# Second layer of a two-layer transformer block: the first key block of probabilities times v in three f32r passes, the scaling of the probabilities on ScalarE, and new orders of the units

## The diff under test

In the second layer only:

- v of the first key block is kept as high and low parts (`v0_high_done`, `v0_low_done`), and so is the transposed probability block of the first 128 keys (`probsT0_part`). The product of the two becomes three f32r passes. The second key block stays a plain f32 product.
- ScalarE's copy of the transposed probabilities writes the high part, and a new VectorE step, `low_probsT0`, subtracts it from the PSUM bank. `low_v0` does the same for v, once per unit.
- The scaling of the probabilities by the reciprocal of their sum moves from VectorE (`normalise`, which did both) to ScalarE (`scale_probs`). VectorE keeps the reciprocal (`inverse_sum`).
- The lists of steps of the second layer's units, and of the last unit of the first layer, have new orders on TensorE, VectorE, ScalarE and GpSimd.

```diff
+        probsT0_low = sb("probsT0_low", [2, T], F32R)
+        probsT0_part = [probsT_part[0][:, :, 0], probsT0_low]
...
@@ ScalarE
                 else:
-                    act.activation(dst[:, 0:T], ps_tr[h % 2][:, 0:T], ACT.Copy)
-                    last = act.activation(dst[:, T + P:2 * T], ps_tr[h % 2][:, T + P:2 * T], ACT.Copy)
-                last.then_inc(probsT_copied, 1)
+                    act.activation(probsT0_part[0][:, h % 2], ps_tr[h % 2][:, 0:T], ACT.Copy)
+                    act.activation(dst[:, T + P:2 * T], ps_tr[h % 2][:, T + P:2 * T],
+                                   ACT.Copy).then_inc(probsT0_high_done, 1)
...
+            def scale_probs(U, h):
+                act.wait_ge(inv_done, 4 * U + h + 1)
+                for t in range(NT):
+                    n = T if t else P
+                    last = act.activation(probs[:, h, t, 0:n], probs[:, h, t, 0:n], ACT.Copy, scale=inv_sum[:, h, t:t + 1])
+                last.then_inc(probs_done, 1)
...
+            def unit_2(U):
...
+                exp_head(U, 0, 1)
+                add_bias(V, 0, heads_v)
+                scale_probs(U, 0)
+                exp_head(U, 1, 1)
+                add_bias(V, 1, heads_v)
+                copy_probsT(U, 0, 1)
+                scale_probs(U, 1)
+                exp_head(U, 2, 1)
+                copy_probsT(U, 1, 1)
+                add_bias(V, 2, heads_v)
+                scale_probs(U, 2)
+                exp_head(U, 3, 1)
+                o_high(U, 0, 1, heads)
+                scale_probs(U, 3)
+                copy_probsT(U, 2, 1)
+                copy_probsT(U, 3, 1)
+                add_bias(V, 3, heads_v)
+                o_high(U, 1, 1, heads)
+                copy_v_2(U, 0, V)
+                copy_v_2(U, 1, V)
...
@@ VectorE
+            def low_probsT0(U, h):
+                dve.wait_ge(probsT0_high_done, 4 * (U - UL) + h + 1)
+                dve.tensor_tensor(probsT0_part[1][:, h % 2], ps_tr[h % 2][:, 0:T], probsT0_part[0][:, h % 2].bitcast(F32),
+                                  ALU.subtract).then_inc(probsT_copied, 1)
+
+            def low_v0(V):
+                dve.wait_ge(v0_high_done, V - UL + 1)
+                dve.tensor_tensor(v_part[1][:, 0], ps_proj[0][:], v_part[0][:, 0].bitcast(F32), ALU.subtract).then_inc(v0_low_done, 1)
+
+            def inverse_sum(U, h):
+                dve.wait_ge(exp_done, 4 * U + h + 1)
+                dve.reciprocal(inv_sum[:, h], row_sum[:, h]).then_inc(inv_done, 1)
...
@@ TensorE, probs_v
-                pe.matmul(ps_o[:, base:base + T], v[:, 0, h * D:(h + 1) * D], probsT[:, h % 2, 0], start=True, stop=(layer == 1))
+                if layer == 0:
+                    pe.matmul(ps_o[:, base:base + T], v[:, 0, h * D:(h + 1) * D], probsT[:, h % 2, 0], start=True, stop=False)
+                else:
+                    for n, (a, w) in enumerate(PASSES):
+                        pe.matmul(ps_o[:, base:base + T], v_part[a][:, 0, h * D:(h + 1) * D], probsT0_part[w][:, h % 2],
+                                  start=(n == 0), stop=(n == 2), skip_group_check=True)
...
@@ TensorE, unit_2
+                scores(U, 0, 1, (xT_copied, xT_count))
+                project(V, 0, nl, w_v)
+                scores(U, 1, 1)
+                scores(U, 2, 1)
+                project(V, 1, nl, w_v)
+                transpose_probs(U, 0, 1)
+                scores(U, 3, 1)
+                project(V, 2, nl, w_v)
+                transpose_probs(U, 1, 1)
+                probs_v(U, 0, 1)
+                project(V, 3, nl, w_v)
+                probs_v(U, 1, 1)
+                transpose_probs(U, 2, 1)
+                project(V, 4, nl, w_v)
+                transpose_probs(U, 3, 1)
+                out_project(U, 0, w_u)
+                probs_v(U, 2, 1)
+                probs_v(U, 3, 1)
+                out_project(U, 1, w_u)
+                project(V, 5, nl, w_v)
+                out_project(U, 2, w_u)
+                out_project(U, 3, w_u)
```

More of the change, by code:

```diff
@@ L186, in build @@
         v_copied = sem("v_copied")
+        v0_high_done = sem("v0_high_done")
+        v0_low_done = sem("v0_low_done")
+        probsT0_high_done = sem("probsT0_high_done")
         tr_done = sem("tr_done")
@@ L525, in unit_2_first @@
                 ln_power(ln + 1)
+                split_low(U)
                 start_y(b)
@@ L720, in copy_v, with copy_v_2 @@
                 act.activation(v[:, t], ps_proj[t][:], ACT.Copy).then_inc(v_copied, 1)
+            def copy_v_2(U, t, V):
+                act.wait_ge(proj_done, 6 * V + 5 + t)
+                if t == 0:
+                    act.wait_ge(pv_done, 4 * U + 4)
+                    act.activation(v_part[0][:, 0], ps_proj[0][:], ACT.Copy).then_inc(v0_high_done, 1)
+                else:
+                    act.activation(v[:, 1], ps_proj[1][:], ACT.Copy).then_inc(v_copied, 2)
+            def scale_probs(U, h):
[4 more added lines that the diff above has]
+                last.then_inc(probs_done, 1)
             def o_high(U, pair, layer, heads=0):
@@ L980, in unit_2 @@
                 exp_head(U, 0, 1)
+                add_bias(V, 0, heads_v)
+                scale_probs(U, 0)
                 exp_head(U, 1, 1)
-                add_bias(V, 0, heads_v)
                 add_bias(V, 1, heads_v)
                 copy_probsT(U, 0, 1)
+                scale_probs(U, 1)
                 exp_head(U, 2, 1)
                 copy_probsT(U, 1, 1)
+                add_bias(V, 2, heads_v)
+                scale_probs(U, 2)
                 exp_head(U, 3, 1)
-                add_bias(V, 2, heads_v)
                 o_high(U, 0, 1, heads)
-                add_bias(V, 3, heads_v)
+                scale_probs(U, 3)
                 copy_probsT(U, 2, 1)
                 copy_probsT(U, 3, 1)
+                add_bias(V, 3, heads_v)
                 o_high(U, 1, 1, heads)
-                copy_v(U, 0, V)
-                copy_v(U, 1, V)
+                copy_v_2(U, 0, V)
+                copy_v_2(U, 1, V)
             def unit_2_epilogue(U, n, b):
@@ L1001, in unit_2_epilogue @@
                 heads_v = first_head(act, V)
+                exp_head(U, 0, 1)
                 add_bias(V, 0, heads_v)
-                exp_head(U, 0, 1)
                 exp_head(U, 1, 1)
                 add_bias(V, 1, heads_v)
+                scale_probs(U, 0)
+                scale_probs(U, 1)
+                exp_head(U, 2, 1)
+                add_bias(V, 2, heads_v)
                 copy_probsT(U, 0, 1)
-                exp_head(U, 2, 1)
                 copy_probsT(U, 1, 1)
                 exp_head(U, 3, 1)
-                add_bias(V, 2, heads_v)
+                add_bias(V, 3, heads_v)
+                scale_probs(U, 2)
+                scale_probs(U, 3)
                 o_high(U, 0, 1, heads)
                 copy_probsT(U, 2, 1)
-                add_bias(V, 3, heads_v)
                 copy_probsT(U, 3, 1)
+                o_high(U, 1, 1, heads)
+                copy_v_2(U, 0, V)
                 xT_out(n, b, 1)
-                o_high(U, 1, 1, heads)
-                copy_v(U, 0, V)
-                copy_v(U, 1, V)
+                copy_v_2(U, 1, V)
             def unit_2_last(U, n, b):
@@ L1025, in unit_2_last @@
                 exp_head(U, 0, 1)
+                gate_exp_of(0)
                 exp_head(U, 1, 1)
+                scale_probs(U, 0)
+                scale_probs(U, 1)
+                exp_head(U, 2, 1)
                 copy_probsT(U, 0, 1)
-                gate_exp_of(0)
-                exp_head(U, 2, 1)
                 copy_probsT(U, 1, 1)
                 exp_head(U, 3, 1)
+                gate_exp_of(1)
+                scale_probs(U, 2)
+                scale_probs(U, 3)
                 o_high(U, 0, 1, heads)
                 copy_probsT(U, 2, 1)
-                gate_exp_of(1)
                 copy_probsT(U, 3, 1)
@@ L1641, in unit_1_last @@
                 epilogue_1_stats(b, 2)
+                normalise(U, 2, 0)
+                rotate_b(V, 0)
+                rotate_b(V, 1)
+                epilogue_1_mean(b, 2)
+                normalise(U, 3, 0)
                 rotate_sum(V, 0)
-                normalise(U, 3, 0)
-                epilogue_1_mean(b, 2)
                 o_low(U, 0, 0)
-                rotate_b(V, 1)
+                epilogue_1_out(b, 2)
                 rotate_a(V, 1)
                 rotate_a(V, 2)
-                epilogue_1_out(b, 2)
+                rotate_sum(V, 1)
+                rotate_a(V, 3)
                 rotate_b(V, 2)
                 rotate_b(V, 3)
-                rotate_a(V, 3)
                 o_low(U, 1, 0)
-                rotate_sum(V, 1)
                 rotate_sum(V, 2)
                 rotate_sum(V, 3)
+                low_v0(V)
                 add_y(U)
@@ L1664, in unit_2_first @@
                 epilogue_1_stats(b, 0)
+                epilogue_1_mean(b, 0)
+                inverse_sum(U, 0)
                 row_max(U, 1, 1)
-                epilogue_1_mean(b, 0)
-                normalise(U, 0, 1)
```

(127 more changed lines are left out.)

84 lines of the change are left out of this document (30 added, 54 removed).

## What the kernel has to compute

```python
q = q * cos + _rotate_half(q) * sin
k = k * cos + _rotate_half(k) * sin
scores = jnp.einsum('bhqd,bhkd->bhqk', q, k) / math.sqrt(HD)
causal = jnp.tril(jnp.ones((s, s), bool))
scores = jnp.where(causal[None, None], scores, jnp.finfo(jnp.float32).min)
probs = jax.nn.softmax(scores.astype(jnp.float32), axis=-1).astype(q.dtype)
out = jnp.einsum('bhqk,bhkd->bhqd', probs, v)
out = out.transpose(0, 2, 1, 3).reshape(b, s, H * HD)
return out @ wo + bo
```

## Where the time went without the edit

| | before |
|---|---|
| median of 3 runs | 1396.9 us (1396.48 to 1398.28) |
| the profiled execution's own time | 1397.0 us |
| its span in the trace | 1395.0 us |
| TensorE (PE) busy, share of the span | 1370.6 us, 98% |
| weight loads (PEld) | 1241.7 us, 89% |
| VectorE (DVE) | 1152.5 us, 83% |
| ScalarE (ACT) | 951.2 us, 68% |
| GpSimd (POOL) | 416.2 us, 30% |
| the chain that ended last, by engine | PE 91%, DVE 4%, ACT 2%, issue 2%, DMA 1% |

### Its profile

How to read it: one execution, slowest core, us unless ns; L and a number is a source line. 1 busy time by engine, 2 the same in 40 slices (tenths; PEclk the granted TensorE clock), 3 DMA queues, 4 the chain that set the end, 5 groups by cost and what they waited for, 6 DMA issues and landing times.

```text
span 1395.0 us, 33558 instructions
## 1 busy us (share of the span) xinstructions
PE 1370.6 (98%) x9299; PEld 1241.7 (89%) x9299; DVE 1152.5 (83%) x3151; ACT 951.2 (68%) x3348; POOL 416.2 (30%) x510
## 2 busy tenths in 40 slices
PE   8999999999999999999999999999999999999997
PEld 7888888888888888888889999999999999998896
DVE  7787787787777777878898888888888888888888
ACT  7677776776776776777766666666666665666884
POOL 4344333333333333565531111111111111111754
PEclk9999999999999999999999999999999999999999
DMA  4211111112112112222244444444444444442112
GB/s 151 91 61 67 54 68 67 53 64 71 53 60 75 53 60 83 76 83 83 83 129 136 135 126 129 130 135 133 131 135 135 131 130 132 115 114 73 31 38 69
DMA packets 77594, 130.59 MB, mean 94 GB/s; under 512 B 10961, under 2 KB 17393, under 8 KB 77553
## 3 DMA queue, kind: packets, MB, share of 16 engines
q1 hardware_dynamic: 77408, 130.00, 30.6%
q10 hardware_dynamic: 144, 0.07, 0.0%
HBM read 26.22 MB, written 4.19 MB: 22 GB/s over the span
## 4 chain that ended last, share of the span: by engine, by line
PE 91%; DVE 4%; ACT 2%; issue 2%; DMA 1%; SPq 0%; ACTq 0%; DVEq 0%; POOL 0%
PE ps_proj L1900 24%; PE ps_proj L1867 13%; PE ps_y L2005 12%; PE ps_tr L1963 7%; PE ps_s L1949 6%; PE ps_s L1945 6%; PE ps_o L1992 5%; PE ps_o L1976 5%; PE ps_tr L1917 4%; PE ps_o L1978 3%; PE ps_proj L2047 2%; PE ps_tr L2073 1%; DVE qkT_low L1124 1%; PE ps_s L2019 1%; PE ps_o L2073 1%
## 5 line engine op out<-in xcount | busy, mean ns | idle before, releaser
L1192 DVE TENSOR_SCALAR probs<-probs,inv_sum 128x256 f32<-128x256 f32 (+1 forms) x512 | 172.1, 378 | 9.1
L712 ACT ACTIVATE probs<-probs,neg_max 128x128 f32<-128x128 f32 (+1 forms) x256 | 114.1, 453 | 93.5 <-DVE neg_max L1181 93.4
L425 POOL CAST w_high<-w_stage (+1 forms) x64 | 40.0, 626 | 427.8 <-DMA w_stage<-in_weights 427.8
L1867 PE MATMUL ps_proj<-xq_high,w_high 128*128 128x256 f32 x512 | 156.9, 307 | 0.0
L2005 PE MATMUL ps_y<-w_high,oT_high 128*128 128x256 f32 (+1 forms) x512 | 149.5, 292 | 1.3 <-DVE oT_low L1204 0.6
L703 ACT ACTIVATE scratch<-ps_proj 128x128 f32<-128x128 f32 x504 | 132.7, 285 | 26.4 <-PE ps_proj L1900 26.4
L1867 PE MATMUL ps_proj<-xq_low,w_high 128*128 128x256 f32 x512 | 144.8, 283 | 0.0
L1867 PE MATMUL ps_proj<-xq_high,w_low 128*128 128x256 f32 x512 | 144.6, 282 | 0.0
L2005 PE MATMUL ps_y<-w_low,oT_high 128*128 128x256 f32 (+1 forms) x512 | 143.7, 281 | 0.0
L2005 PE MATMUL ps_y<-w_high,oT_low 128*128 128x256 f32 (+1 forms) x512 | 143.7, 281 | 0.0
L457 POOL TENSOR_TENSOR rstd_qk<-meansq,minus_half 128x4 f32<-128x4 f32 x128 | 134.8, 1053 | 10.0
(11 more groups left out here) (235 smaller groups left out, 4551.5 us busy)
## 6 DMA issues: line engine op xcount, KB each, us to landing
w_stage<-in_weights SPq DMA_DIRECT2D x64, 256.0 KB, 2.6
scratch<-rot_a SPq DMA_DIRECT2D x128, 128.0 KB, 2.3
base_sum<-rot_b SPq DMA_DIRECT2D x128, 128.0 KB, 2.3
xq_high<-xT_high SPq DMA_DIRECT2D x63, 256.0 KB, 2.3
xq_low<-xT_low SPq DMA_DIRECT2D x63, 256.0 KB, 2.4
xv_high<-xT_high SPq DMA_DIRECT2D x63, 256.0 KB, 2.3
xv_low<-xT_low SPq DMA_DIRECT2D x63, 256.0 KB, 2.4
res<-in_x SPq DMA_DIRECT2D x14, 256.0 KB, 2.8
```

Of the source, the lines that this page charges most:

```text
L712: last = act.activation(probs[:, h, t, 0:n], src, ACT.Exp, scale=1.0 if layer == 0 else -1.0, bias=neg_max[:, h, t:t + 1], accum_out=row_s ...
L1192: last = dve.tensor_scalar(probs[:, h, t, 0:n], probs[:, h, t, 0:n], inv_sum[:, h, t:t + 1], None, ALU.mult)
L1867: last = pe.matmul(ps_proj[i % 2][:, hh * T:(hh + 1) * T], w_part[w][:, lo:lo + D], xq_part[a][:, c], start=(hh == 0 and n == 0), stop=(n ...
```

## Timing with the edit

New time over old: 1.0212, so slower.

The changed kernel takes 1427.5 us (median of 4 runs, 1427.17 to 1427.73) against 1397.6 for the kernel before (4 runs): a ratio of 1.0212, with a 95% interval of 1.0199 to 1.0224. The change costs 30 us where I had forecast a gain of 9.

A forecast was written before the change was run, and what follows sets the result against it. The prediction took TensorE to bound the second layer: 1396.9 us minus 9.7 saved by the cheaper products is 1387.2, plus about one microsecond for waits in the first, last and epilogue units, giving 1388.2 us, range 1384 to 1400.

The forecast's parts named there:

- The saving on TensorE: Second layer, first key block: three f32r products replace one f32 product per head, 0.354 against 0.43 us, saving 9.7 us.
- The loads of VectorE and ScalarE: Per second-layer unit, VectorE goes from 15.6 to about 14.8 us and ScalarE from 11.4 to 14.1; both fit.
- The step that failed: Second layer: TensorE's new orders put work between most steps of a head's path, so nearly all of 9.7 us arrives.
- The way to the other side: ScalarE scales heads 2 and 3 late, TensorE waits 0.5 us per unit: costs 16 us, kernel 1403; slower 0.20.

## Afterwards

### Why the prediction was wrong

The prediction was 1388.2 us, with a range of 1384 to 1400; the kernel took 1427.5.

Here a unit is the work on one sequence and four heads, and a steady unit is one of the 23 in the middle of the second layer that all take the same time. A head's path is the chain of its steps from the exponential to the output projection, over ScalarE, VectorE and TensorE.

**The saving on TensorE: right.** This step was that three f32r passes in place of one f32 product save 9.7 us. With the three passes alone, on low operands that nobody computes, the steady unit fell from 17.90 to 17.59 us and the kernel took 1390.1 us against 1398.8, 8.7 less. The Trainium skill, "FP8 and Floating Point Precision", section "TensorE Precision Notes", counts four passes through the array for true FP32, which makes it four against three. The trace agrees in direction, with 0.43 against 0.35 us, a ratio of 0.82 where the passes alone would give 0.75.

**The loads of VectorE and ScalarE: right.** The prediction put VectorE at 14.8 us and ScalarE at 14.1 us of a unit. Measured were 80.25 and 74.51 us in 100, which is 15.0 and 14.0 us of the unit of 18.75. That both loads fit into a unit, as the prediction said, was true and did not help.

**The step that failed: that the new orders put enough of TensorE's work between the steps of a head, so that nearly all of the saving arrives.** For such waits its sum held about one microsecond in all. TensorE waits in every steady unit of the changed kernel. Its weight loads stand 0.43 us for the low part of head 1's probabilities, 0.49 for head 3's scaling and 0.36 for oT_low, and its work of 17.6 us takes 18.75: 1.15 us of waiting per unit, 26 us in 23 units. Against the kernel before that is 0.85 us each, 19.5 of the 30 us. The first units of the layer, the epilogue units and the first layer's last unit lose the rest; their waits were not taken apart by runs.

**The main cause of the 30 us is that the change adds steps to a head's path, the low parts on VectorE and the scaling in ScalarE's queue, and that TensorE has too little work in between to cover them, in the old orders as in the new.** The three passes without those steps took the kernel to 1390.1 us. With the low parts of v and of the probabilities computed on VectorE, in the old orders, it took 1429.2 us. The scaling on ScalarE alone, in the old orders, took it to 1429.0 us although it relieves VectorE. Both together in the old orders took it to 1463.6 us. The new orders win back 36 us of this. They have costs of their own: with the new orders and the scaling on ScalarE, but the f32 product and no low parts, the kernel took 1420.0 us, and with the new orders and the scaling on VectorE 1437.3 us. One such cost is that they put each output projection close behind the products that it reads. With the scaling left out, TensorE had 2.05 us of work behind head 1's product while oT_high and oT_low (the high and low parts of the products, on ScalarE and VectorE) took 2.17 us. Another is that they put a rotation that waits for a DMA of 2.3 us ahead of head 1's low part. With that one pair exchanged the kernel took 1417.9 us, with the scaling left out instead 1422.8, and with both 1411.6, still 14 us above the kernel before. No single wait is the cause. Several paths of nearly the same length stand behind each other, and taking one away uncovers the next.

**The way to the other side that the prediction named** was head 3's scaling late behind the exponential and oT_high, 0.5 us per unit, with a kernel at 1403. This wait is there, at 0.49 us. The prediction missed that it comes together with two others. Its weight was also wrong: 0.20 for slower, since 14.8 us of VectorE and 14.1 of ScalarE in a unit of 17.6 looked like room. They were not: with only the scaling moved to ScalarE, ScalarE is busy for 71% and TensorE waits for it in each unit.

What stays open: how short a unit could be with all of the change's operations in the best order. The shortest measured here is 18.35 us, still above the 17.90 of before. Each added step was tried at one or two places of its list, so the 31 us for the low parts and the 30 us for the scaling are prices of those places. How the 30 us of the changed kernel divide between low parts, scaling and orders also stays open, since each wait that goes uncovers another.

### What to carry to other kernels

Where TensorE has no idle time, a cheaper product is worth its saving only if the steps that make its operands delay nothing that TensorE waits for. Price these steps by the longest path from the PSUM bank to the product, step by step through each engine's fixed list, and not by the engines' busy shares. For each pair "product, then the reader of its result", add up the work that TensorE has in between and compare it with the length of the path over the other engines: here 2.05 us of work against a path of 2.17 was enough to lose, and so was 2.12 against 2.05: the output projection that reads heads 2 and 3 lost about 0.2 us in the changed kernel. So the work must be longer than the path by a margin, which was not measured. A step that waits for a DMA should not stand in a list ahead of a step that TensorE waits for: exchanging one such pair was worth 9.6 us.

### What the hardware showed that I had not expected

A stop costs TensorE more than the idle time in its own row. Three f32r passes of 256 columns take 0.35 to 0.36 us in a stream and 0.62 us as the first work after a wait; three transposes take 0.33 and 0.55 us. Ahead of head 1's product the row of PE shows 3.7 us of waiting in 16 units, 0.23 each, and the extra of about 0.26 us counts as busy. The row of the weight loads shows 0.43 for the same stop, and its three waits add up to 1.28 us per unit where 1.15 us were lost, so it is the row to read. It gives somewhat too much: 0.99 against 0.76 us lost in the kernel with the pair exchanged. The Trainium skill, "TensorE: Matmul & The Clock Gate", section "Single matmul latency", gives a single bf16 matmul a constant of about 166 ns on top of its columns when the clock is high. The extra of 0.22 to 0.27 us here, with f32 and f32r operands and a granted clock of 1.00, is larger, and the measurement decides for this kernel.

For the same reason TensorE's busy share hardly shows such stops. It was 98% of the span in both kernels, and 98.5 against 100.0 us in a stretch of 100, where the units were 4.7% longer.
